# Attention with split keys: transposed weights in three slots, value-side low halves shared by VectorE and GpSimd, inputs laid out in long runs

**Trace summary.** The page is one execution under the profiler, slowest core; times in us unless marked ns, Lnnn a source line. Parts: engine busy times, 40 slices in busy tenths (PEclk is TensorE's granted clock), DMA queues, the critical chain, the costliest instruction groups (busy, mean ns, idle before and its releaser), DMA issues.

```text
span 454.8 us, 5608 instructions; the slowest of 8 cores (443.9 to 454.8 us)
## 1 busy us (share of the span) xinstructions
PE 416.3 (92%) x1968; PEld 193.0 (42%) x1968; DVE 223.1 (49%) x510; ACT 160.7 (35%) x308; POOL 112.6 (25%) x119
## 2 busy tenths in 40 slices
PE   4999975599999997999999999999999999998980
PEld 1544422144444443444444444444444444444440
DVE  4699966737576544532433242533433343454322
ACT  5554528444432150402412332643141213335110
POOL 0001526986341211221132131112201020120110
PEclk9999989699999998999999999999999999999996
DMA  8999994698476559834572554536254434434321
GB/s 218 285 316 314 258 252 152 144 320 229 108 180 129 135 180 159 161 74 122 131 155 53 116 138 79 137 87 138 46 147 109 94 90 95 94 69 95 71 48 50
DMA packets 92707, 65.72 MB, mean 145 GB/s; under 512 B 70400, under 2 KB 72448, under 8 KB 92544
## 3 DMA queue, kind: packets, MB, share of 16 engines
q1 hardware_dynamic: 89472, 54.81, 48.7%
q0 software_dynamic: 3200, 10.49, 9.6%
HBM read 45.36 MB, written 3.15 MB: 107 GB/s over the span
## 4 chain that ended last, share of the span: by engine, by line
PE 69%; DMA 15%; SPq 9%; DVE 3%; issue 1%; ACT 1%; POOL 0%; POOLq 0%; DVEq 0%; ACTq 0%
PE O L688 31%; PE T L665 14%; PE S L665 12%; DMA spare<-p_rows 11%; PE B L665 9%; SPq L406 5%; DMA wv<-x_t 4%; PE A L727 2%; SPq L422 2%; DVE p_rows L1099 1%; SPq L510 1%; SPq L400 1%; DVE stats L1112 0%; SPq L513 0%; ACT x_cols L851 0%
## 5 line engine op out<-in xcount | busy, mean ns | idle before, releaser
L688 PE MATMUL O<-x_rows,spare 128*128 128x512 f16 x768 | 181.5, 388 | 16.5 <-DMA spare<-p_rows 16.3
L688 PEld LDWEIGHTS O<-x_rows,spare 128*128 128x128 f16 x768 | 75.5, 100 | 108.7 <-DMA spare<-p_rows 21.0
L665 PE MATMUL S<-x_cols,y 128*128 128x512 f16 x384 | 89.3, 384 | 3.9 <-issue 3.3
L665 PE MATMUL T<-x_cols,y 128*128 128x512 f16 x384 | 87.4, 379 | 0.0
L1099 DVE TENSOR_TENSOR p_rows<-rows,p_rows 128x512 f16<-128x512 f32 x64 | 46.0, 721 | 28.5 <-ACT p_rows L851 28.1
L665 PEld LDWEIGHTS S<-x_cols,y 128*128 128x128 f16 x384 | 37.7, 99 | 51.0 <-issue 6.8
L595 POOL DMA_INDIRECT rows<-adj,pick x32 | 30.8, 961 | 110.7 <-DVE p_rows L1099 108.8
L851 ACT ACTIVATE p_rows<-rows 128x512 f16<-128x512 f32 x64 | 39.8, 623 | 48.8 <-DMA spare<-p_rows 48.7
L665 PEld LDWEIGHTS T<-x_cols,y 128*128 128x128 f16 x384 | 37.6, 98 | 45.3
L1085 DVE CUSTOM_DVE_ANT_0 rows<-T,rows 128x512 f32<-128x512 f32 x32 | 22.0, 688 | 64.5 <-issue 39.5
L1085 DVE CUSTOM_DVE_ANT_0 rows<-S,rows 128x512 f32<-128x512 f32 x32 | 22.0, 688 | 48.5 <-issue 28.1
(11 more groups left out here) (150 smaller groups left out, 308.0 us busy)
## 6 DMA issues: line engine op xcount, KB each, us to landing
rows<-adj_own SPq DMA_DIRECT2D x32, 256.0 KB, 8.5
x_rows<-x SPq DMA_DIRECT2D x7, 1024.0 KB, 17.9
x_rows<-x_t SPq DMA_DIRECT2D x4, 1024.0 KB, 17.1
spare<-x_t SPq DMA_DIRECT2D x2, 1024.0 KB, 11.8
wv<-x_t SPq DMA_DIRECT2D x2, 1024.0 KB, 14.6
spare<-adj_own SPq DMA_DIRECT2D x8, 256.0 KB, 4.3
x_rows<-wq SPq DMA_DIRECT2D x4, 256.0 KB, 5.2
x_rows<-wk SPq DMA_DIRECT2D x4, 256.0 KB, 5.7
```

Of the source, the lines that this page charges most:

```text
L665: mm = pe.matmul(psum, sta(a, k), mov(b, k), start=(k + a + b == 0), stop=(k == KC - 1 and a == 1))
L688: mm = pe.matmul(O[n % 2][:, :], pT[:, k % 2, a, j, :], xn[:, g * JB + j, b, :], start=(g + j + a + b == 0), stop=(g == G - 1 and j == JB ...
```

**Starting point.**

- median of 3 runs: 457.18 us (456.06 to 457.59)
- the profiled execution, its own time: 457.02 us
- its span (slowest core, core 4): 454.8 us
- spans of the eight cores: 443.9 to 454.8 us
- TensorE busy: 416.3 us (92%), 1968 instructions
- VectorE busy: 223.1 us (49%)
- ScalarE busy: 160.7 us (35%)
- GpSimd busy: 112.6 us (25%)
- TensorE's idle time that ended with a transpose landing: 16.3 us, in 9 waits
- HBM read: 45.36 MB

**Task.**

```python
def L0(x, adj):                       # x 4096 x 512, adj 4096 x 4096, f32
    q = x @ Wq.T + bq; k = x @ Wk.T + bk; v = x @ Wv.T + bv
    a = q @ k.T / sqrt(512) + adj + adj
    return softmax(a) @ v
def L1(X, A):                         # 8 heads of 64
    feats = einsum('nf,hfd->hnd', X, W)
    dense = leaky_relu(e_self[:, :, None] + e_neigh[:, None, :], 0.2)
    dense = dense + (-1e10 * (1 - A))[None]
    return relu(concat_heads(softmax(dense) @ feats + b))
x = layernorm(x + L0(x, adj))
x = layernorm(x + L1(x, adj))
```

**Change tried.** The inputs x and x transposed, and the core's own transposed rows, come from the host in blocks whose partition rows lie in one run (8 KB for a block of 512 keys, where the loads read runs of 2 KB; 2 KB for a tile of the core's own rows, where they read runs of 512 B), and the bias bq comes as 128 x 4. The exponentials' halves and their transposes have three slots. ScalarE and VectorE prepare two blocks ahead of the transposes and the queue issues two transposes ahead. GpSimd makes half of each row block's low halves, and VectorE the other half (`xn_low`). Three row blocks of x are loaded ahead of the first transposes instead of four or five, and the three small loads move from ahead of them to tile 0, block 4. VectorE makes the first two low halves of the exponentials between the last sums of tile 1.

```diff
-        pr = sb("p_rows", [P, 2, 2, KB], F16)
+        pr = sb("p_rows", [P, NP, 2, KB], F16)          # NP = 3
+        third = sb("p_third", [P, 2, JB, P], F16)
-        pT = spare[:, 0:2, :].bitcast(F16).rearrange("p s (a j q) -> p s a j q", a=2, j=JB)
+        pT = [spare[:, s, :].bitcast(F16).rearrange("p (a j q) -> p a j q", a=2, j=JB) for s in range(2)] + [third]
+        def rows_split(eng, count):
+            eng.wait_ge(xn_lo, count)
+            eng.wait_ge(xn_lo_shared, count)
 @sync
             def turn_exp(k):
                 sp.wait_ge(p_lo, k + 1)
-                if k < 2:
+                if k == 0:
                     keys_split(sp, G)
-                else:
-                    sp.wait_ge(pv_done, k - 1)
+                elif k >= NP:
+                    sp.wait_ge(pv_done, k - NP + 1)
             def load_xt(g):
-                sp.dma_start(xt_stage[g % NXT], x_t[:, g * KB:(g + 1) * KB].rearrange("(c p) k -> p c k", p=P)
+                sp.dma_start(xt_stage[g % NXT], x_t_blocks[g].rearrange("p (c k) -> p c k", c=KC)
             def load_x(g):
-                    sp.wait_ge(xn_lo, g - 2)
-                sp.dma_start(xn_stage[g], x[g * KB:(g + 1) * KB, :].rearrange("(j p) d -> p j d", p=P)
+                    rows_split(sp, g - 2)
+                sp.dma_start(xn_stage[g], x_n_blocks[g].rearrange("p (j d) -> p j d", j=JB)
             def tiles(b, e):
-                turn_exp(b * G)
+                for k in range(NP - 1):
+                    turn_exp(b * G + k)
                 if b == 0:
-                    load_x(KC)
+                    for g in range(3, KC):
+                        load_x(g)
                 ...
-                        if n * G + g + 1 < e * G:
-                            turn_exp(n * G + g + 1)
-                        if n == 0 and g < G - KC - 1:
-                            load_x(KC + 1 + g)
+                        if n * G + g + NP - 1 < e * G:
+                            turn_exp(n * G + g + NP - 1)
+                        if n == 0 and g < KC:
+                            load_x(KC + g)
+                        if (n, g) == (0, 4):
+                            load_small()
-            sp.dma_start(bqc[:, :], bq.rearrange("(c p) -> p c", p=P), allow_slow_non_contiguous=True).then_inc(bq_in, 16)
+            sp.dma_start(bqc[:, :], bq).then_inc(bq_in, 16)
-            for g in range(KC):
+            for g in range(3):
                 load_x(g)
 @gpsimd
-                for j in range(JB):
+                for j in range(JB // 2, JB):
                     ins = pool.tensor_tensor(xn[:, JB * g + j, 1, :], xn_stage[g][:, j, :], xn[:, JB * g + j, 0, :],
                                              ALU.subtract)
-                ins.then_inc(xn_lo, 1)
-                if g == G // 2:
+                ins.then_inc(xn_lo_shared, 1)
+                if g == 3:
                     gather_rows("head", PICKS)
 @scalar
-                for k in range(LAG):
+                for k in range(NP):
                     exponent(b, k)
-                exp_hi(b * G)
+                    if k < NP - 1:
+                        exp_hi(b * G + k)
                 ...
-                        if n * G + g + LAG < e * G:
-                            exponent(*divmod(n * G + g + LAG, G))
-                        if n * G + g + 1 < e * G:
-                            exp_hi(n * G + g + 1)
+                        if n * G + g + NP < e * G:
+                            exponent(*divmod(n * G + g + NP, G))
+                        if n * G + g + NP - 1 < e * G:
+                            exp_hi(n * G + g + NP - 1)
 @vector
+            def xn_low(g):
+                dve.wait_ge(xn_hi, g + 1)
+                ts = slice(JB * g, JB * g + JB // 2)
+                dve.tensor_tensor(xn[:, ts, 1, :], xn_stage[g][:, 0:JB // 2, :], xn[:, ts, 0, :], ALU.subtract
+                                  ).then_inc(xn_lo, 1)
             def tiles(b, e):
-                exp_lo(b * G)
+                if b:
+                    exp_lo(b * G)
+                    exp_lo(b * G + 1)
+                else:
+                    xn_low(1)
                 for n in range(b, e + 1):
                     for g in range(G):
-                        if n * G + g + 1 < e * G:
-                            exp_lo(n * G + g + 1)
+                        if n * G + g + NP - 1 < e * G:
+                            exp_lo(n * G + g + NP - 1)
                         ...
+                        if n == 0 and g + 2 < G:
+                            xn_low(g + 2)
             for i, (m, g) in enumerate(first_scores):
+                if m == 1 and g >= G - 2:
+                    if g == G - 1:
+                        exp_lo(0)
+                        xn_low(0)
+                        exp_lo(1)
+                    largest(m, g)
+                    places(m, g)
                 add(m, g)
                 if m == 0 and g + 2 < G:
                     xt_low(g + 2)
-                if i % 2 and i // 2 + 1 < G:
+                if i % 2 and i // 2 + 1 < G - 1:
                     scan_pair(i // 2 + 1)
```

More of the change, by code:

```diff
@@ L29, with adj_resnorm_kernel @@
 LN2 = 0.6931471805599453
-def adj_resnorm_kernel(nc, x, x_t, x_own, x_own_t, adj, adj_own, wq, bq, wk, wv_t, bv, w1, b1, a_self, a_neigh, out):
+def adj_resnorm_kernel(nc, x, x_n_blocks, x_t_blocks, x_own, x_own_t_blocks, adj, adj_own, wq, bq, wk, wv_t, bv, w1, b1, a_self, a_neigh, out):
     N, D = x.shape
@@ L44, in adj_resnorm_kernel @@
     LAG = 2
+    NP = 3
     NY = 3
@@ L180, in adj_resnorm_kernel @@
         xn_in = [sem(f"xn_in{k}") for k in range(KC)]
-        xt_hi, xt_lo, xt_scaled, xt_lo_shared, xn_hi, xn_lo = sems("xt_hi xt_lo xt_scaled xt_lo_shared xn_hi xn_lo")
+        xt_hi, xt_lo, xt_scaled, xt_lo_shared, xn_hi, xn_lo, xn_lo_shared = sems(
+            "xt_hi xt_lo xt_scaled xt_lo_shared xn_hi xn_lo xn_lo_shared")
         own_hi, own_lo, head_done, head_y_hi, head_y_set, head_y_full, head_y_lo = sems(
@@ L191, in adj_resnorm_kernel @@
         p_hi, p_lo, pv_done = sems("p_hi p_lo pv_done")
-        p_turned = [sem("p_turned0"), sem("p_turned1")]
+        p_turned = [sem(f"p_turned{k}") for k in range(NP)]
         rs_set, rinv_set, z_set = sems("rs_set rinv_set z_set")
@@ L203, in adj_resnorm_kernel @@
         ok_chain, bound_part, bound_ready, flag_set = sems("ok_chain bound_part bound_ready flag_set")
-        (g_m_in, g_w_in, g_x_in, g_turned, g_copied, g_feats_done, g_feats_set, g_en_done, g_en_set, g_en_out, g_en_in,
-         g_adj_in, g_chain, g_logits, g_shift, g_exp, g_tr, g_pc, g_mm, g_o, g_res_in, g_res, g_mv, g_rstd, g_norm,
+        (g_m_in, g_w_in, g_x_in, g_turned, g_copied, g_feats_done, g_feats_set, g_en_done, g_en_set, g_en_in,
+         g_adj_in, g_chain, g_logits, g_shift, g_exp, g_tr, g_pc, g_mm, g_o, g_res, g_mv, g_rstd, g_norm,
          g_stored) = [sem(f"general_{name}") for name in (
              "m_in", "weights_in", "x1_in", "x1_turned", "x1_copied", "feats_done", "feats_set", "e_done", "e_set",
-             "e_out", "e_in", "adj_in", "chain", "logits", "shift", "exp", "turned", "copied", "multiplied", "heads_set",
-             "residual_in", "result", "moments", "rstd", "normed", "stored")]
+             "e_in", "adj_in", "chain", "logits", "shift", "exp", "turned", "copied", "multiplied", "heads_set",
+             "result", "moments", "rstd", "normed", "stored")]
         HEADS = H * OWN
@@ L318, in turned @@
         def turned(k):
-            return p_turned[k % 2], 16 * (k // 2 + 1)
+            return p_turned[k % NP], 16 * (k // NP + 1)
         def columns(v):
@@ L393, in load_rows @@
                 elif what == "head" and own(n):
-                    dst = columns(dst)
-                    src = x_own_t[:, t * P:(t + 1) * P].rearrange("(c p) q -> p c q", p=P)
+                    src = x_own_t_blocks[t]
                 elif own(n):
@@ L411, in turn_exp @@
                 sp.wait_ge(p_lo, k + 1)
-                if k < 2:
+                if k == 0:
                     keys_split(sp, G)
-                else:
-                    sp.wait_ge(pv_done, k - 1)
-                sp.dma_start_transpose(pT[:, k % 2].rearrange("p a j q -> p (a j) q"),
-                                       pr[:, k % 2].rearrange("p a m -> p (a m)")).then_inc(p_turned[k % 2], 16)
+                elif k >= NP:
+                    sp.wait_ge(pv_done, k - NP + 1)
+                dst = pT[k % NP][:, :, :, :].rearrange("p a j q -> p (a j) q")
+                sp.dma_start_transpose(dst, pr[:, k % NP].rearrange("p a m -> p (a m)")).then_inc(p_turned[k % NP], 16)
             def load_xt(g):
@@ L443, in load_weight, with load_small @@
                 sp.dma_start(wst[:, k % 2, :], src[(k % KC) * P:(k % KC + 1) * P, :]).then_inc(w_in[k % 2], 16)
+            def load_small():
+                sp.dma_start(bvb[:, :], row_of(bv)).then_inc(small_in, 16)
+                sp.dma_start(b1b[:, :], row_of(b1)).then_inc(small_in, 16)
```

(58 more changed lines are left out.)

**Outcome.** Faster: a run takes 3.2% less time than it did.

The changed kernel took 442.34 us (median of 4 runs, 439.97 to 463.69), the kernel before 457.07 us beside it: a ratio of 0.9683, 95% interval 0.9617 to 0.9749. The profiled execution took 440.97 us, and its spans are 434.2 to 439.2 us, where before's were 443.9 to 454.8 us.

A forecast was written before the change was run, and what follows sets the result against it. TensorE, busy 416 of 455 us, was taken as the bound; 9.5 us at tile 0's start, about 1 us from longer runs and about 1 us from the third slot made 457.2 - 11.5, about 446 us (438.5 to 453.5).

The forecast's parts named there:

- What bounds it: TensorE, waiting for transposed weights where tile 0 starts: Whole kernel: TensorE busy 416 of 455 us, most idle time outside opening and end where tile 0 starts, awaiting transposed weights.
- The first weighted sum comes 2 to 3 us sooner: Tile 0's start: the first low half of the weights, made between tile 1's sums, should come 2 to 3 us sooner.
- The queue stands behind loads that wait for GpSimd: Tile 0: later transposes queue behind loads of x awaiting GpSimd, unbroken for 24.13 us; sharing and two transposes ahead help.
- the 9.5 us that were to come back at tile 0: Tile 0's start, 75 to 120 us: some 15.5 us could come back, about 6 us is left, giving 9.5 us.
- Longer runs: about 1 us: Longer runs in a stage whose TensorE is busy for 11.57 of 15 us should give about 1 us.
- The third slot: about 1 us in the later tiles: Later tiles: the third slot should give about 1 us.
- The way to a slower kernel: 75 to 120 us: VectorE gets 23 us on top of 25.6, sets the pace, about 461 us; slower had chance 0.08.

The follow-up runs named there:

- GpSimd alone again: The changed kernel with only the sharing undone, GpSimd making all low halves of the row blocks and VectorE none: 444.56 us, ratio 0.9687 to the kernel before.

**Why the prediction was right in its time and wrong in some of its terms.**

The forecast was 446 us (438.5 to 453.5) and faster; the time was 442.3 us against 457.1. The main cause is the third slot with work two blocks ahead: with two slots put back alone the kernel kept a ratio of 0.9886 to the time before, where the whole change gave 0.9683 and, run once more, 0.9706, so 8 to 9 of some 14 us hang on it. The other cause is the opening: with the slots alone in the kernel before, the first weighted sum started at 81.3 us, with the whole change, on the same chip, at 74.4 us (medians of eight cores, as all points in time here). Of these 6.9 us the long runs bring 4.0; what brings the others no run shows by itself. After the first weighted sum the slots alone do all that the whole change does: 50.2 us for tile 0 and 314.1 us for the rest in both, against 54.3 and 318.0 us with two slots put back.

The slots alone gave a ratio of 0.9889 (about 5 us, but with an interval of 0.9792 to 0.9987), and all the rest without them 0.9886 (about 5 us). By the middles of these ratios some 3 to 4 us come only from both together; the interval leaves that open.

- *What bounds it: TensorE, waiting for transposed weights where tile 0 starts.* Right. These waits fell from 16.3 to 5.4 us in the slowest core (over the eight cores, from 12.1 to 18.1 us before to 2.9 to 5.4 us after), with the same 1968 matmuls.
- *The first weighted sum comes 2 to 3 us sooner because its low half is made between the last sums of tile 1.* The wait ahead of it fell by 2.4 us, from 5.77 to 3.34 us. No run undid this part alone, so the cause is read from the traces only; where the low half stayed behind those sums (the slots alone) the wait was 5.3 to 8.9 us over the cores.
- *The queue stands behind loads that wait for GpSimd, and sharing GpSimd's work and sending two transposes ahead free it.* This step failed in its cause and its size; only sending ahead held. Of the 9.5 us that were to come back at tile 0, 6.5 to 7.5 were put on it; between the first weighted sum and tile 1 the change won 3.6 us (52.8 to 49.2 us). The queue did wait for GpSimd, 5.8 to 9.2 us over the cores before. But with the slots alone it still waited 6.7 to 8.7 us and tile 0 was as short as with the whole change, and with two slots put back it didn't wait for GpSimd and tile 0 was 4.1 us longer. Sharing brought nothing that the times show: with GpSimd alone again the ratio was 0.9687. Nor did the order of loads: with two loads put back ahead of the second transpose two runs took 444.25 and 445.72 us, where the whole change took 444.9 us on the same chip. What shortens tile 0 is the lead of two blocks, of which the two transposes ahead, possible only with the third slot, are a part. Some of the gain is lost again to VectorE: in six of eight cores TensorE waits 0.9 to 3.8 us in tile 0 for the low half of a query tile, and in the slowest core its next 12 matmuls take 4.25 us instead of 2.75 us.
- *Longer runs: about 1 us.* Probably too small. With short runs put back alone the first weighted sum came 4.0 us later, tile 1 came 2.2 us later, and the ratio was 0.9739 against 0.9683 and 0.9706, which is 1.5 to 2.6 us, with intervals that overlap. The row that was used, TensorE busy 11.57 of 15 us from 60 to 75 us, shows only the 3.4 us of idleness in that window; it doesn't show that from 30 to 55 us the cores had their DMA engines busy at 0.97 to 1.00, where faster loads could bring the opening forward.
- *The third slot: about 1 us in the later tiles.* Too small: from tile 1 to the end 318.3 us became 313.7 us, 4.6 us, and with two slots put back alone it was 318.0 us. From 130 to 440 us the slowest core had waited 5.3 us of the 16.3 us for transposes; the forecast gave these tiles 1 us. A wait can cost more than its length: behind one of 2.42 us at the end of tile 1 (177.95 us) the next 12 matmuls took 4.35 us instead of 2.75 us, at a granted clock of 0.50 (1.2 GHz) from 178 to 180 us, after TensorE had stood idle.
- *The way to a slower kernel: VectorE sets the pace with 23 us more work.* It happened in small. VectorE was busy for 31.9 us from 75 to 120 us where it had been 25.6 us: 6.4 us more, not 23. Its low halves of the row blocks took 1.56 us for 1024 elements each, and its other work got faster with GpSimd's break: the low halves of the weights took 0.99 us in the mean, against 2.01 us in the slowest core with GpSimd alone again.

By stages of the profiled cores (medians): the first weighted sum came 6.4 us sooner where 3 to 4 were forecast, tile 0 after it took 3.6 us less where about 7 were, and the rest 4.6 us less where 1 was. The errors partly cancelled, 14.6 us against 11.5, so that the time came so near is partly luck.

**What to carry to other kernels.**

Add up the waits by stage and price each stage: here a third of the gain (4.6 of 14.7 us) came from the later tiles, where 5.3 us of waits for transposes had lain. Where a chain passes three engines and a DMA per block, one more slot lets a slow transfer pass unseen; that the queue in between stands still is no loss as long as what it feeds is made far enough ahead. Undo a part of a bundle and also try it alone: the two together showed here, by the profiles, that the slots act after the first weighted sum and the other parts before it. And an advance early in a stage is worth only what the next resource in that stage can use: here, in the slowest core, VectorE came to the low half of a query tile 6.65 us after its high half was there, and TensorE waited.

**What the runs showed of the hardware.**

VectorE's subtraction of two SBUF tiles (512 elements, f32 and f16 to f16) takes 0.68 us by itself and up to 5.41 us beside GpSimd's subtractions. From the run with GpSimd alone again, core 0:

```profile
90.04 5.41 DVE L1119 TENSOR_TENSOR p_rows<-rows,p_rows 128x512 f16<-128x512 f32 x1
...
90.41 4.49 POOL L653 TENSOR_TENSOR x_rows<-x_rows 128x512 f16<-128x512 f32 x4
...
95.37 0.68 DVE L1061 MAX8 cand<-rows 128x8 f32<-128x512 f32 x1
```

It ends at 95.45 us, half a microsecond after GpSimd's four (94.90 us). The search for an index, with one data input, takes 685 ns in this run and in the changed kernel. The Trainium skill, GPSIMD Engine Reference, section Specifications, says that GpSimd shares its SBUF interfaces with VectorE and that the contention is with VectorE instructions that have two SBUF inputs or run in a two-port mode; the trace agrees, with 2006 against 989 ns for the subtraction (means of six, GpSimd alone again against the changed kernel) and 685 against 685 ns for the search. A cast of 128 x 8 elements, with one input, slowed too, from 0.17 to 1.01 us; whether it ran in a two-port mode no run shows.

Runs of 8 KB instead of 2 KB raised what all eight cores moved at once in the busy opening, from 30 to 55 us: 331 to 339 GB/s a core in the changed kernel against 301 to 318 before, and in the later runs 316 to 325 in the changed kernel against 293 to 323 with short runs put back alone (seven of its eight cores at 308 or less), at a DMA share of 0.96 to 1.00 in each.
